# Two attention layers and an expert layer on one core: norms spread over units, rows turned through another PSUM bank, projections taken out ahead of an exponential

**Profiler page.** How to read it: one execution, slowest core, us unless ns; L and a number is a source line. 1 busy time by engine, 2 the same in 40 slices (tenths; PEclk the granted TensorE clock), 3 DMA queues, 4 the chain that set the end, 5 groups by cost and what they waited for, 6 DMA issues and landing times.

```text
span 2188.6 us, 38283 instructions
## 1 busy us (share of the span) xinstructions
PE 1861.2 (85%) x12142; PEld 1481.1 (68%) x12142; DVE 1570.2 (72%) x3685; ACT 1308.8 (60%) x3728; POOL 1212.5 (55%) x1299
## 2 busy tenths in 40 slices
PE   4889888998888998999899899999950999999980
PEld 3666666666665766776667676777650999999980
DVE  6867877786776687778777877777742577777755
ACT  2545555554555576777677767777731566667650
POOL 5523533332453587678767876766306565566645
PEclk9999999999999999999999999999975999999995
DMA  5000110000110000000001010000005455555523
GB/s 212 25 25 25 38 36 25 25 25 25 39 35 25 25 25 25 25 25 25 25 25 42 23 35 25 25 25 11 11 1 192 165 195 194 195 200 201 201 81 112
DMA packets 83269, 147.38 MB, mean 67 GB/s; under 512 B 4656, under 2 KB 60464, under 8 KB 82736
## 3 DMA queue, kind: packets, MB, share of 16 engines
q1 hardware_dynamic: 80048, 137.14, 18.3%
q0 software_dynamic: 3072, 8.39, 1.2%
HBM read 127.16 MB, written 18.35 MB: 66 GB/s over the span
## 4 chain that ended last, share of the span: by engine, by line
PE 65%; DVE 14%; ACT 8%; issue 7%; POOL 6%; DMA 0%; ACTq 0%; POOLq 0%; DVEq 0%
PE bank L763 6%; PE bank L768 6%; PE bank L753 6%; PE bank L739 5%; PE bank L743 4%; PE bank L856 4%; PE bank L858 4%; PE bank L857 4%; PE bank L781 3%; PE bank L704 3%; PE bank L782 3%; PE bank L783 3%; DVE probs L1144 3%; PE bank L705 3%; PE bank L706 3%
## 5 line engine op out<-in xcount | busy, mean ns | idle before, releaser
L958 ACT ACTIVATE probs<-bank,negmax 128x128 f32<-128x128 f32 (+3 forms) x768 | 412.0, 536 | 275.8 <-DVE negmax L1132 274.1
L1132 DVE TENSOR_REDUCE negmax<-bank 128x1 f32<-128x128 f32 (+3 forms) x768 | 364.8, 475 | 200.3 <-PE bank L745 199.8
L969 ACT ACTIVATE probsT<-bank 128x128 f32<-128x128 f32 (+3 forms) x768 | 343.1, 447 | 248.9 <-PE bank L753 242.5
L1144 DVE TENSOR_SCALAR probs<-probs,rinv 128x128 f32<-128x128 f32 (+3 forms) x768 | 468.5, 610 | 0.1
L753 PE MATMUL bank<-identity,probs 128*128 128x128 f32 x1920 | 344.2, 278 | 35.2 <-ACT probsT L969 20.8
L575 POOL TENSOR_TENSOR times_cos<-projected,cosT 128x512 f32<-128x512 f32 x80 | 109.4, 1368 | 357.3 <-ACT projected L935 357.0
L753 PEld LDWEIGHTS bank<-identity,probs 128*128 128x128 f32 x1920 | 208.3, 142 | 91.5 <-DVE probs L1144 44.0
L608 POOL TENSOR_TENSOR q_hl<-projected,ones 64x512 fp32r<-64x512 f32 x128 | 137.9, 1077 | 146.0 <-issue 137.2
L856 PE MATMUL bank<-slot_hi,w_hi 128*128 128x256 f32 x736 | 210.6, 286 | 2.0 <-DVE slot_lo L1297 2.0
L858 PE MATMUL bank<-slot_hi,w_lo 128*128 128x256 f32 x736 | 208.9, 284 | 0.0
L857 PE MATMUL bank<-slot_lo,w_hi 128*128 128x256 f32 x736 | 208.8, 284 | 0.0
(11 more groups left out here) (182 smaller groups left out, 5102.1 us busy)
## 6 DMA issues: line engine op xcount, KB each, us to landing
w_even<-w_in_dram SPq DMA_DIRECT2D x36, 1024.0 KB, 7.0
w_odd<-w_in_dram SPq DMA_DIRECT2D x33, 1024.0 KB, 7.0
w_qkv<-wa_in_dram SPq DMA_DIRECT2D x16, 768.0 KB, 4.4
w_qkv<-wb_in_dram SPq DMA_DIRECT2D x16, 768.0 KB, 4.3
w_o<-oa_in_dram SPq DMA_DIRECT2D x16, 512.0 KB, 3.7
w_o<-ob_in_dram SPq DMA_DIRECT2D x16, 512.0 KB, 3.8
slot_tok<-slot_rows SPq DMA_DIRECT2D x23, 256.0 KB, 9.5
slot_results<-result SPq DMA_DIRECT2D x23, 256.0 KB, 2.2
```

The source lines that it names most:

```text
L958: act.activation(probs[:, i, 0:w], score_bank[unit % N_SCORE][:, 0:w], ACT.Exp, bias=negmax[:, i:i + 1], accum_out=rowsum[:, i:i + 1]).the ...
L969: act.activation(probsT[:, j % 2, i, 0:q + 1, q * P:(q + 1) * P], turn_bank[unit % N_TURN][:, 0:(q + 1) * P].rearrange("p (k n) -> p k n", ...
L1132: dve.tensor_reduce(negmax[:, i:i + 1], score_bank[unit % N_SCORE][:, 0:(Q_ORDER[unit % QT] + 1) * P], AX_X, ALU.max, negate=True).then_in ...
L1144: dve.tensor_scalar(probs[:, i, 0:w], probs[:, i, 0:w], rinv[:, i:i + 1], None, ALU.mult)\
```

**Old kernel.**

| What | Number |
|---|---|
| time, median of 3 runs | 2193.84 us (2192.15 to 2196.68) |
| profiled execution: its time, its span | 2190.33 us, 2188.6 us |
| TensorE matmuls busy | 1861.2 us, 85% of the span |
| VectorE busy | 1570.2 us, 72% |
| ScalarE busy | 1308.8 us, 60% |
| GpSimd busy | 1212.5 us, 55% |
| mean granted clock of TensorE | 0.947 of full speed |

**Computes.**

```python
x = x + _layernorm(_L0_attn_ref(_layernorm(x), q_project, k_project, v_project, ..., o_project, ln_weight))
x = x + _layernorm(_L0_ffn_ref(_layernorm(x), ln1_w, wq, wk, wv, wo, ln2_w, gate_w, w1, w2, w3))
# _L0_attn_ref: h = _rmsnorm(x, ln_weight); q, k, v = projections of h plus biases; q, k = _rope(q), _rope(k)
#   softmax(q @ k.T * scale + causal mask) @ v, then @ o_project.T
# _L0_ffn_ref: h = x + attention(rmsnorm(x, ln1_w)); then h + moe(rmsnorm(h, ln2_w)), two of eight experts a token
```

**Modification.** The statistics, the scaling and the kept rows of a norm become one event per tile of 128 rows instead of one event per four tiles. The turned rows go through `o_bank` instead of `x_bank`, at units 9 and 13 instead of 4 and 8 in the first layer (11 and 19 in the second); VectorE takes them in the unit of the turn and no longer one unit later. V is turned at unit 5 instead of 6 in the first layer, and at 4 instead of 5 in the second. ScalarE takes a projected tile out of `x_bank` ahead of the exponential of the same unit; before, it did so behind it. TensorE's projection of K waits for the last turned rows of its sequence.

```diff
 OWN = (
...
-     3: [("split_o", 1, -1), ("values", 2, -1)], 4: [("split_o", 2, -1), ("project", T_K, 1)],
-     6: [("turn_v", 0, 0), ("split_o", 3, -1), ("project", 0, 1)], 7: [("values", 3, -1)], 8: [("project", 1, 1)],
+     3: [("split_o", 1, -1), ("values", 2, -1)], 4: [("split_o", 2, -1), ("project", T_K, 1)], 5: [("turn_v", 0, 0)],
+     6: [("split_o", 3, -1), ("project", 0, 1)], 7: [("values", 3, -1)], 8: [("project", 1, 1)],
...
-     5: [("turn_v", 0, 0), ("split_o", 1, -1)], 6: [("split_o", 2, -1)], 7: [("split_o", 3, -1), ("values", 3, -1)],
+     4: [("turn_v", 0, 0)], 5: [("split_o", 1, -1)], 6: [("split_o", 2, -1)],
+     7: [("split_o", 3, -1), ("values", 3, -1)],
...
-JOIN = {3: [("split_o", 0, -1), ("values", 2, -1)]}
-NORM_INPUT = (("norm_stats", 0, 8), ("norm_gather", 0, 9), ("norm_scale", 0, 9), ("norm_rows", 1, 8),
-              ("rows", 2, 4, 0), ("rows", 2, 8, 1))
-NORM_MIDDLE = (("add_stats", 0, 3), ("add_gather", 0, 4), ("add_scale", 0, 4), ("add_norm", 0, 6), ("add_rows", 0, 8),
-               ("norm_stats", 1, 1), ("norm_gather", 1, 2), ("norm_scale", 1, 2), ("norm_rows", 1, 6),
-               ("rows", 2, 4, 0), ("rows", 2, 8, 1), ("keep_rows", 2, 11))
-NORM_MIDDLE_B = (("add_stats", 0, 6), ("add_gather", 0, 7), ("add_scale", 0, 7), ("add_norm", 0, 10),
-                 ("add_rows", 0, 16), ("norm_stats", 1, 5), ("norm_gather", 1, 6), ("norm_scale", 1, 6),
-                 ("norm_rows", 1, 12), ("rows", 2, 5, 0), ("rows", 2, 19, 1), ("keep_rows", 2, 23))
+JOIN = {3: [("split_o", 0, -1), ("values", 2, -1)], 4: [], 5: [("split_o", 1, -1), ("turn_v", 0, 0)]}
+def spread(kind, step, units):
+    return tuple((kind, step, u, i) for i, u in enumerate(units))
+NORM_INPUT = (*spread("norm_stats", 0, (6, 7, 8, 9)), ("norm_gather", 0, 10), ("norm_scale", 0, 10),
+              *spread("norm_rows", 1, (6, 7, 8, 9)), ("rows", 2, 9, 0), ("rows", 2, 13, 1))
+NORM_MIDDLE = (*spread("add_stats", 0, (5, 6, 7, 8)), ("add_gather", 0, 9), ("add_scale", 0, 9),
+               *spread("add_norm", 0, (12, 13, 14, 15)), ("add_rows", 1, 1),
+               *spread("norm_stats", 1, (6, 7, 8, 9)), ("norm_gather", 1, 10), ("norm_scale", 1, 10),
+               *spread("norm_rows", 2, (1, 2, 3, 4)), ("rows", 2, 9, 0), ("rows", 2, 13, 1),
+               *spread("keep_rows", 3, (5, 6, 7, 8)))
+NORM_MIDDLE_B = (*spread("add_stats", 0, (8, 10, 11, 12)), ("add_gather", 0, 13), ("add_scale", 0, 13),
+                 *spread("add_norm", 0, (18, 20, 22, 24)), ("add_rows", 0, 28),
+                 *spread("norm_stats", 1, (8, 10, 11, 12)), ("norm_gather", 1, 13), ("norm_scale", 1, 13),
+                 *spread("norm_rows", 1, (19, 20, 22, 24)), ("rows", 2, 11, 0), ("rows", 2, 19, 1),
+                 *spread("keep_rows", 2, (24, 25, 27, 28)))
...
-X_NUMBER = in_order(("project", "output", "rows"), [("rows", 0, (0, False)), ("rows", 1, (0, False))]
-                    + [("project", t, 0) for t in FIRST_TILES])
-O_NUMBER = in_order(("values", "turn_v"), [])
+FIRST_ROWS = [("rows", k, (0, False)) for k in range(KT)]
+X_NUMBER = in_order(("project", "output"), [("project", t, 0) for t in FIRST_TILES])
+O_NUMBER = in_order(("values", "turn_v", "rows"), FIRST_ROWS)
...
 # TensorE
             def project(step, t):
-                pe.wait_ge(x_bank_empty, X_NUMBER["project", t, step])
+                number = X_NUMBER["project", t, step]
+                if number:
+                    pe.wait_ge(x_bank_empty, number)
+                if t == T_K and step % G == 0:
+                    pe.wait_ge(o_bank_empty, O_NUMBER["rows", KT - 1, (step % FIRST // G, layer(step) == 1)] + 1)
...
             def turn_rows(k, key):
-                number = X_NUMBER["rows", k, key]
-                pe.wait_ge(rows_ready, NORM_NUMBER[key] + 1)
+                number = O_NUMBER["rows", k, key]
+                pe.wait_ge(rows_ready, QT * (NORM_NUMBER[key] + 1))
                 if number:
-                    pe.wait_ge(x_bank_empty, number)
+                    pe.wait_ge(o_bank_empty, number)
...
 # ScalarE
             for n in range(LAST_SLOT):
                 if 0 <= n - LAG < ALL_UNITS:
                     take_turned(n - LAG)
+                for kind, which, of in EVENTS.get(n, []):
+                    if kind == "project":
+                        take_projection(of, which)
                 if n < ALL_UNITS:
                     exponentials(n)
                 for kind, which, of in EVENTS.get(n - 1, []):
                     if kind == "values":
                         take_values(of, which)
                 for kind, which, of in EVENTS.get(n, []):
-                    if kind == "project":
-                        take_projection(of, which)
-                    elif kind == "turn_v":
+                    if kind == "turn_v":
                         take_v(of)
...
 # VectorE
                 for kind, which, of in EVENTS.get(n - 1, []):
                     if kind == "project" and which != T_V and layer(of) == 0:
                         rotate(of, which)
-                    elif kind == "rows":
-                        take_rows(which, of)
...
-                        stats_of(x, batch(of[0]))
+                        tile_stats(x, of[0] * QT + which)
+                    elif kind == "rows":
+                        take_rows(which, of)
```

More of the change, by code:

```diff
@@ L156, in in_order @@
     return {e: i for i, e in enumerate(order)}
-X_NUMBER = in_order(("project", "output", "rows"), [("rows", 0, (0, False)), ("rows", 1, (0, False))]
-                    + [("project", t, 0) for t in FIRST_TILES])
-O_NUMBER = in_order(("values", "turn_v"), [])
-ROWS_NUMBER = in_order(("rows",), [("rows", 0, (0, False)), ("rows", 1, (0, False))])
+FIRST_ROWS = [("rows", k, (0, False)) for k in range(KT)]
+X_NUMBER = in_order(("project", "output"), [("project", t, 0) for t in FIRST_TILES])
+O_NUMBER = in_order(("values", "turn_v", "rows"), FIRST_ROWS)
+ROWS_NUMBER = in_order(("rows",), FIRST_ROWS)
 NORM_ORDER = [(0, False)] + sorted({e[2] for ev in EVENTS.values() for e in ev if e[0] == "norm_stats"},
@@ L317, in program @@
         root_ready = sem("root_ready")
+        stats_ready = sem("stats_ready")
         norm_gathered = sem("norm_gathered")
@@ L639, in _ @@
                         at = tiles_of(of[0])
-                        pool.wait_ge(add_normed, of[0] + 1)
+                        pool.wait_ge(add_normed, QT * (of[0] + 1))
                         pool.tensor_tensor(x[:, at, :], x[:, at, :], acc[:, at, :], ALU.add).then_inc(add_done, 1)
@@ L710, in turn_rows @@
             def turn_rows(k, key):
-                number = X_NUMBER["rows", k, key]
-                pe.wait_ge(rows_ready, NORM_NUMBER[key] + 1)
+                number = O_NUMBER["rows", k, key]
+                pe.wait_ge(rows_ready, QT * (NORM_NUMBER[key] + 1))
                 if number:
-                    pe.wait_ge(x_bank_empty, number)
+                    pe.wait_ge(o_bank_empty, number)
                 for i in range(QT):
-                    mm = pe.transpose(x_bank[:, i * P:(i + 1) * P], htok[:, i, k * P:(k + 1) * P], identity[:, :])
+                    mm = pe.transpose(o_bank[:, i * P:(i + 1) * P], htok[:, i, k * P:(k + 1) * P], identity[:, :])
                 mm.then_inc(rows_turned, 1)
@@ L949, in take_rows @@
                 act.wait_ge(rows_turned, ROWS_NUMBER["rows", k, key] + 1)
-                act.activation(hT_hi[:, hT_slot(b), k, :], x_bank[:, :], ACT.Copy,
+                act.activation(hT_hi[:, hT_slot(b), k, :], o_bank[:, :], ACT.Copy,
                                scale=ln_w[:, int(middle), k:k + 1]).then_inc(hT_high_ready, 1)
@@ L971, in take_turned, with scaled @@
                                ACT.Copy).then_inc(pt_ready, 1)
[L973 to L977, removed]
+            def scaled(dst, factor, shifts, src, i, done):
+                act.activation(dst[:, i, :], src[:, i, :], ACT.Identity, scale=factor[:, i:i + 1],
+                               bias=shifts[:, i:i + 1]).then_inc(done, 1)
             for t in TILE_ORDER:
@@ L1006, in _ @@
                         act.wait_ge(add_scaled, of[0] + 1)
-                        scaled(acc, add_scale, add_shift, acc, of[0], add_normed)
+                        scaled(acc, add_scale, add_shift, acc, QT * of[0] + which, add_normed)
                     elif kind == "keep_rows":
-                        scaled(acc, inv1, keep_shift, x, of[0], kept)
+                        scaled(acc, inv1, keep_shift, x, QT * of[0] + which, kept)
                 for which, of in splits_at(n):
@@ L1073, in _ @@
         def _(dve):
-            count = [0, 0]
+            count, measured = [0, 0], [0]
             def link(ins):
@@ L1084, in stats_of, with tile_stats @@
                 link(ins)
+            def tile_stats(src, i):
+                dve.bn_stats(stats[:, i, :], src[:, i, :]).then_inc(stats_ready, 1)
+                measured[0] += 1
             def gather(tiles):
@@ L1093, in batch, with norm_rows @@
```

(25 more changed lines are left out.)

**Predicted.** TensorE was taken to bound attention, with about 169 us idle. Waits of 77.3 us less 15 and 10 (though 21 was estimated for the first) left about 52, credited at 60 per cent: 31 us, so 2163 us, range 2140 to 2192.

**Outcome.** New time over old: 0.9746, so faster.

The changed kernel takes 2137.13 us (median of 4 runs, 2134.71 to 2142.70) against 2192.99 us before in the same rounds: a ratio of 0.9746, 95% interval 0.9724 to 0.9769, or about 56 us less. The profiled execution took 2137.44 us, with a span of 2135.7 us.

A forecast was written before the change was run, and what follows sets the result against it.

The forecast's parts named there:

- each saving must come out of idle time: TensorE in attention: busy 1411 of 1580 us, matmuls only moved, so savings can come only from about 169 us idle.
- which waits go: TensorE's waits for V's copy, the bank behind V's projection and turned rows in the projections' bank: together 77.3 us.
- the new waits: Values' bank asked for every other unit: 1.3 us in each of 16 first-layer steps, about 21 us; row turns some 10.
- a discount of 40 per cent on what was left: Some waits are only the last of several ending close together, so about 60 per cent of 52 us is credited, 31 us.
- spreading the norms "counted inside": Spreading the norms' bursts got no saving of its own; it was counted inside the credited 31 us.
- savings of their own: V's earlier turn: nearly all of 26.2 us at the values product; ScalarE's earlier take: most of 12.8 us behind V's projection.
- The strongest way to the other side: Early V and row turns stall TensorE, held exponentials delay VectorE's inversions: about 2205 us; chance of slower by over 0.2%: 0.12.

**Why the prediction's direction was right and its size was not.**

The prediction was faster by 31 us, to 2163 us with a range down to 2140. The kernel takes 2137.13 us, 56 us less than before. The main cause of the gain is that TensorE stops less often and for less time at two PSUM banks that other engines empty, and that the same matmuls then take less time, in part because its granted clock falls less often: 50.1 of the 56 us came in the first attention layer, 27.5 us of them as less idle time (99.7 to 72.2 us, in 74 and 45 stretches) and 22.6 us as less busy time for the same matmuls (657.6 to 635.0 us).

**Wrong, and the step that failed: "each saving must come out of idle time".** The prediction took TensorE's busy time as fixed because no matmul was added or removed. Summed over both layers, idle time fell by 27.5 us, near the 31 us that were forecast, but busy time fell by a further 28.5 us. The second layer shows it without any mixture: idle 60.1 us before and after, busy 755.1 and 749.2 us, granted clock 0.99 and 1.00. Its time at the lower of the clock's two levels (1.2 and 2.4 GHz) in which TensorE was busy fell from 16.0 to 3.1 us, which at half speed is 6.4 us, near the 5.9 us that were gained. How a wait costs busy time is seen in one product: before the change, the eight matmuls of a values product took 3.91 us behind a wait of 2.17 us and 2.32 us elsewhere. In the first layer the busy time at the lower level fell from 65 to 41 us, which accounts for about 12 of the 22.6 us. The other 10 or 11 us go with the number of stops: the busy time less half of what lies at the lower level is 625 us in the kernel before, with 74 idle stretches, 629 us in the changed kernel with both V's earlier turn and ScalarE's earlier take undone, with 71, 623 us with either one undone, with 57, and 615 us in the changed kernel, with 45. No run shows why, and matmul ends in the trace are modelled.

**Right: which waits go.** The forecast named 77.3 us of waits. After the change the values product no longer waits for V's copy (26.2 us before), the projections and outputs no longer wait for the low part of the turned rows (14.4 and 13.1 us), the row turns no longer wait for a projection (10.8 us), and the projection behind V's no longer waits for the bank (12.8 us). A wait of 10.8 us that it did not name, of the output projection for GpSimd's split of its weights, went too.

**Right in kind, too small in size: the new waits.** The forecast was 21 us for the earlier turn of V in the first layer and 10 us for the row turns in the values' bank. Measured were 34.9 us at the turn of V, 2.2 us in each of 16 steps where 1.3 us were forecast, and 14.6 us at the row turns.

**Wrong in size: a discount of 40 per cent on what was left.** It was meant for waits that hide behind one another. Such waits exist: in the second layer the waits that went were made up by others, since those for turned probabilities rose (over both layers from 20.8 to 56.6 us) and the idle time stayed at 60.1 us. With the row turns in the other bank and the rest as before, the kernel gained 17.7 us, 2174.55 against 2192.21, while its wait for V rose from 26.2 to 34.9 us. But over the whole change the 77.3 us less the measured new waits (28.9 us more than before at the turn of V, and 14.6 us) leave about 34 us, and 27.5 us of idle time went: a discount of a fifth. That idle time came out near the forecast 31 us is partly luck, as new waits that were put too low and a discount that was put too high cancelled.

**Wrong: spreading the norms "counted inside".** With the norms' work bundled again at the old places in the schedule, and all else as changed, the kernel took 2150.07 us, 13 us more. In its profiled execution the first layer was 7.8 us longer and the second 4.3 us. In the second the output projection again waited 10.1 us for a weight split on GpSimd, which stood behind the norm's scale computation, but most of that took the place of other waits. Whether the places or the spreading over four units does it was not tried apart.

**Not foreseen: two of the parts replace each other.** The prediction gave V's earlier turn and ScalarE's earlier take savings of their own, to be added. With either one undone the kernel took 2143.50 or 2142.16 us, 5 to 6 us more, with intervals that overlap the changed kernel's; with both undone it took 2169.44 us, 32 us more. In the first layer either one alone brings TensorE's busy time from 653.0 to under 630 us and the time at the lower clock from 47.8 to 13.7 us. With neither, 12 of 14 drops of the clock began right behind a wait of about 2.2 us for V; the early take shortens that wait to a mean of 1.75 us, and the early turn of V removes it. With both, the turn of V itself waits 2.2 us a step, part of the drops come back (41.0 us at the lower level), and busy time is 635.0 us, while the idle stretches are fewer (45 against 57).

**The strongest way to the other side** was that the values' bank, now asked for every other unit, would stall TensorE by more than was freed; its 2205 us was given without a sum. These stalls came, 49.5 us of them in the first layer (34.9 at the turn of V, 14.6 at the row turns), and were still less than what went.

The change as a whole is made up of two halves that add. The norms' half, rows in the other bank and norms spread, gave 25.2 us alone (2169.44 against 2194.64); the early half, V and the take, gave 30.6 us alone (2164.01 against 2194.64).

**What to carry to other kernels.**

Where TensorE waits for banks in every step, read its busy time with the granted clock before calling it fixed, and look at the longest waits first: a matmul group that is slower behind a wait is a second price of that wait. Undo parts of a change in pairs as well as singly, since two parts that each cost 5 us to lose may cost 32 us together. Before moving an event, look at which engine's program order it stands behind: before the change V's copy stood behind an exponential that had itself waited 3.53 us for VectorE.

**What the runs showed of the hardware that was not expected.**

The clock fell and rose within single steps of a layer in which TensorE was busy for 635.0 of 707.2 us. After the change, in the timeline of TensorE:

```profile
82.59 1.09 PE L741 MATMUL bank<-identity,vT 128*128 128x128 f32 x4 [2.54 <-DVE oT_lo L1166]
83.47 1.91 PE L755 MATMUL bank<-kT,qT 128*128 128x512 f32 x2
...
92.98 1.02 PE L755 MATMUL bank<-kT,qT 128*128 128x512 f32 x2
...
212.49 0.63 PE L741 MATMUL bank<-identity,vT 128*128 128x128 f32 x4 [2.07 <-DVE oT_lo L1166]
```

Behind a wait of 2.54 us the four turns took 1.09 us and two score matmuls 1.91 us, at a granted clock of 0.50 (82.2 to 85.6 us); ten microseconds later the same two took 1.02 us. A wait of 2.07 us in another step, the last line, was followed by four turns in 0.63 us. Of the 18 idle stretches of 2 us or more in this layer 8 had a drop right behind them, so a wait of about this length did not always lower the clock.

The Trainium skill, "TensorE: Matmul & The Clock Gate", section "A second HAM failure mode: psum-queue depth-cycling", describes a kernel whose small pauses between matmul groups, as it cycles through PSUM banks, let the clock swing between its two levels. This case's traces agree: with the projection taken out ahead of the exponential as the only difference, and the waits at two shared banks moved by it, the first layer's time at the lower level went from 47.8 us to 13.7 us and its busy time from 653.0 to 629.5 us.
